# Row maxima whose bias and mask come from the keys-by-queries table as the stationary operand, and stacks without filler rows

### What does this kernel compute?

```python
xn = layernorm(x)
q, k, v = (heads(xn @ W.T) for W in (Wq, Wk, Wv))      # 16 heads of 8 features, 512 tokens
scores = einsum("bhid,bhjd->bhij", q / sqrt(8), k)
dist = clip(i[:, None] - i[None, :], 0, 128)           # i = arange(512)
scores = scores + rel[:, dist]
scores = where(i[:, None] >= i[None, :], scores, -inf)
y = einsum("bhij,bhjd->bhid", softmax(scores), v)
```

### What does the change do?

In `row_max` the operands of the bias and mask matmuls are exchanged. Before, the stationary side was a placed identity and the moving side a bf16 table with queries on the partitions (`biasS`, or `causS` for the second attention), 64 to 256 columns wide. After, the stationary side is a 64 x 128 piece of a table with keys on the partitions (`biasR`, or `causal`), and the moving side is 64 columns of an identity, once for each block of 64 keys that has a bias or a mask. `biasR` is copied, in bf16, by VectorE and ScalarE out of `biasT`, the table that the later scores use, so the second table `rel_s` and the mask `mask_s` are loaded no more. `biasT` is loaded in two halves, its far value is taken off by one VectorE instruction per half and no longer by one ScalarE instruction per head, and its mask is set by GpSimd earlier in the order.

The stacks have 6 pieces for each of 8 features, 48 rows, and no longer 7. Before, the seventh was a row of zeros (queries) or of ones and zeros (keys) which DMAs filled in the scratch. After, the rows of the maxima lie behind the 48 rows of `qst`, against ones that are loaded once into `kst`; only `st` items use these two rows. The list `TURNS`, from which `ORDER` is made, is new in all seven lines; the first of them is shown.

```diff
...
+    "cCcccccCcCcCCCccCcmmmmmCcmmmmmmMMCCCMmmmmmCMMMsCsMMpMmMsMsscmspMssMpMssmpMMpsMMsmmmmpSMpSSmSMMPSSPMm"
...
-BIAS_AT = {("latn", 0): 0, ("k1", 0): 1}
+BIAS_AT = {item: n for n, item in enumerate(i for i in ORDER if i[0] == "xn")}
+COPIED_AT = {("v0", 0): 0, ("q1", 1): 1}
...
-STACKED = len(BLOCKS[0]) + 1
+STACKED = len(BLOCKS[0])
...
+NEAR = [[(0, 0)], [(1, 0), (0, 1)], [(2, 0), (1, 1)], [(3, 0), (2, 1)]]
...
+        def copy_bias(engine, half):
+            engine.wait_ge(sem["bias_exp"], half + 1)
+            i = int(engine is nc.scalar)
+            for key_half in range(2):
+                dst = biasR[64 * i:64 * i + 64, 4 * half:4 * half + 4, key_half]
+                src = biasT[64 * key_half:64 * key_half + 64].rearrange("p (n i) c -> p n i c", i=2)\
+                    [:, 4 * half:4 * half + 4, i]
+                last = engine.activation(dst, src, ACT.Copy) if i else engine.tensor_copy(dst, src)
+            return last
...
+            def load_bias(half):
+                heads = slice(half * H // 2, (half + 1) * H // 2)
+                sp.dma_start(biasT[:, heads], rel_t[:, heads]).then_inc(sem[f"rel{half}_in"], 16)
-            sp.dma_start(mask_in, mask_s).then_inc(sem["rel_s_in"], 16)
-            half = H * 256 // 2
-            sp.dma_start(tab[:, 0:half], rel_s[:, 0:half]).then_inc(sem["rel_s_in"], 16)
             load([(W0, w0)], "w0_in")
-            sp.dma_start(tab[:, half:], rel_s[:, half:]).then_inc(sem["tab_in"], 16)
+            load_bias(0)
-
-            def store_max_rows(a):
-                for n, rows_in in enumerate((max_zeros, max_ones)):
-                    rows_in = rows_in.unsqueeze(1).broadcast_to((H * DH, BATCHES, T))
-                    sp.dma_start(scr[:, a, n, :, STACKED - 1].rearrange("b r t -> r b t"), rows_in)\
-                        .then_inc(sem[f"max_rows{a}"], 16)
-
-            store_max_rows(0)
-            sp.dma_start(biasT[:].rearrange("p h c -> p (h c)"), rel_t).then_inc(sem["rel_t_in"], 16)
+            load_bias(1)
+            for m in mem:
+                for i in range(2):
+                    k0 = 64 * i + ROWS
+                    sp.dma_start(m.kst[k0:k0 + MAX_PARTS].rearrange("p s n t -> p (s n t)"), ones)\
+                        .then_inc(sem["ones"], 16)
...
-                sp.wait_ge(sem[f"max_rows{a}"], 16 * 2)
...
-                    r = 64 * g + STACKED - 1
-                    sp.dma_start(mem[b].qst[r:r + STACKED * (MAX_PARTS - 1) + 1:STACKED, s],
+                    r = 64 * g + ROWS
+                    sp.dma_start(mem[b].qst[r:r + MAX_PARTS, s],
...
-                    if b == 0:
-                        load([(causS, causal_s)], "caus_in")
-                        store_max_rows(1)
-                        store_max_rows(2)
...
-                return t[64 * i:64 * i + ROWS]
+            def stack_of(t, i, rows=ROWS):
+
+                return t[64 * i:64 * i + rows]
...
-                    near = min(256, keys) if a == 0 else 128
-                    for half in range(2):
-                        skip = 64 * half if a == 1 or near == 256 else 0
-                        for i in range(2):
-                            rows = half_rows(i)
-                            table = biasS[rows, 4 * hf + hl // 2, half, 256 - near:] if a == 0 else causS[rows, half]
-                            mm = nc.tensor.matmul(PS[:, place + i, c - near + skip:c], placed[rows, half],
-                                                  table[:, skip:], start=False, stop=(half == 1))
+                    near = NEAR[qt] if a == 0 else NEAR[qt][:1]
+                    for kt, away in near:
+                        for half in range(2):
+                            k0 = c - keys + 128 * kt + 64 * half
+                            for i in range(2):
+                                rows = slice(64 * i, 64 * i + 64)
+                                table = biasR[rows, 4 * hf + hl // 2, half, 128 * away:128 * away + 128] if a == 0 \
+                                    else causal[rows, half]
+                                mm = nc.tensor.matmul(PS[:, place + i, k0:k0 + 64], table,
+                                                      identb[rows, 64 * i:64 * i + 64], start=False,
+                                                      stop=(half == 1 and kt == near[-1][0]))
...
-                                              stack_of(m.kst, i)[:, u % 2, hl // 2, kt * 128:(kt + 1) * 128],
-                                              stack_of(m.qst, i)[:, u % 2, hl // 2, q0:T], start=True, stop=True)
+                                              stack_of(m.kst, i, ROWS + MAX_PARTS)[:, u % 2, hl // 2,
+                                                                                   kt * 128:(kt + 1) * 128],
+                                              stack_of(m.qst, i, ROWS + MAX_PARTS)[:, u % 2, hl // 2, q0:T],
+                                              start=True, stop=True)
...
-                            pe.wait_ge(sem["bias_max"], 1)
+                            pe.wait_ge(sem["bias_max"], 2)
                         elif u == 3:
-                            pe.wait_ge(sem["bias_max"], 2)
-                        elif u == 1:
-                            pe.wait_ge(sem["caus_in"], 16)
+                            pe.wait_ge(sem["bias_max"], 4)
...
+                        if u == 0:
+                            pe.wait_ge(sem["ones"], 16 * 4)
...
+                if item in COPIED_AT:
+                    copy_bias(nc.scalar, COPIED_AT[item]).then_inc(sem["bias_max"], 1)
...
-                    if item in STAGED_IN_PROBS:
-
-                        act.wait_ge(sem["bias_max"], 1)
-                    else:
+                    if item not in STAGED_IN_PROBS:
...
-                elif item in BIAS_AT:
-
-                    act.wait_ge(sem["rel_t_in"], 16)
-                    act.wait_ge(sem["minus_far"], 1)
-                    for h in heads_of(BIAS_AT[item]):
-                        near = biasT[:, h, :]
-                        last = act.activation(near, near, ACT.Identity, bias=minus_far[:, h:h + 1])
-                    last.then_inc(sem["bias_near"], 1)
...
-                        act.wait_ge(sem["bias_max"], 2)
...
-                for n in range(half * H // 4, (half + 1) * H // 4):
-                    last = dve.scalar_tensor_tensor(biasS[:, n].rearrange("p i c -> p (i c)"), tab_pairs[:, n],
-                                                    rel_far[n], mask_in, ALU.subtract, ALU.add)
-                last.then_inc(sem["bias_max"], 1)
-
+                heads = slice(half * H // 2, (half + 1) * H // 2)
+                dve.wait_ge(sem[f"rel{half}_in"], 16)
+                dve.wait_ge(sem["minus_far"], 1)
+                dve.tensor_tensor(biasT[:, heads], biasT[:, heads],
+                                  minus_far[:, heads].unsqueeze(2).broadcast_to((128, H // 2, 256)), ALU.add)\
+                    .then_inc(sem["bias_near"], 1)
             for item in ORDER:
                 kind, b = item[0], item[1]
                 m, e = mem[b], ev[b]
+                if item in COPIED_AT:
+                    copy_bias(nc.vector, COPIED_AT[item]).then_inc(sem["bias_max"], 1)
...
-                    dve.wait_ge(sem["const_in"], 16 * len(CONST))
-                    dve.wait_ge(sem["rel_s_in"], 32)
-                    if b == 1:
-                        dve.wait_ge(sem["tab_in"], 16)
-                    above_far(b)
+                    above_far(BIAS_AT[item])
...
-                elif kind == "latn" and b == 0:
-                    causal_bias(0)
+                elif item in BIAS_AT:
+                    causal_bias(BIAS_AT[item])
...
-                    if item == ("k1", 0):
-                        causal_bias(1)
```

More of the change, by code:

```diff
@@ L94 @@
 TURNS = (
[L95 to L101, removed]
+    "cCcccccCcCcCCCccCcmmmmmCcmmmmmmMMCCCMmmmmmCMMMsCsMMpMmMsMsscmspMssMpMssmpMMpsMMsmmmmpSMpSSmSMMPSSPMm"
+    "sspPmssPmSpmspmsMpSmMSSPmSpSsPmPmmssssMpSpsmSPMpSMmPSSMMSPssMpsPMMsmpsspMSSPMpSmSSSMPPMmsspPmsMspssS"
+    "mpSpPmSSpPcSMcmmPSSmcMSPScPSSPmScPPMMPcMCcCmMdmMCcCdsscsdscssppMssdCpscdspdMsspcMcMppCpddcCcDcCSSDSS"
+    "DSPSCSScPPCDCSSDDccPPPcSScCPcccCDPccCDCCcCcCdCCCcccCcCccmccccmccCcccccddccdCcmdcCcdcmmcmdcccmcdcmcmc"
+    "mccccdmmdccCdccCCccCdcdMccmcdcccdcCccCCCddMmcCCMDCmMDDmCMCCCCCCDCCCCCDCCMCCDCmDMMCmDCCCMCCMsDDMCmCCD"
+    "MCCCCCCmmCDsDsDmsCmCCCCpMCmCDCMpssmDsMpMsDCmsmmCsmpMsmsppsmspMsMpMsSmSMpSMSPSmSPMSSPmSMSPpSSMPPSMSPS"
+    "SMPssMMPsspsMspsPMsMpsspspsMspMsspspSSSpSSPpSSPSPScPSSScSPPSSPSPPPCC"
 )
@@ L207 @@
                  *(f"weights{n}" for n in range(PLACES_OF_WEIGHTS)), "masked", "minus_far", "bias_near", "dve",
-                 "pool", "const_in", "w0_in", "w1_in", "rope_in", "max_rows0", "max_rows1", "max_rows2", "caus_in",
-                 "rel_s_in", "tab_in", "rel_t_in", "moe0_in", "layer1_in", "built", "cleared",
-                 "bias_max", "bias_exp"]
```

(40 more changed lines are left out.)

### What did one profiled run look like?

How to read it: one execution, slowest core, us unless ns; L and a number is a source line. 1 busy time by engine, 2 the same in 40 slices (tenths; PEclk the granted TensorE clock), 3 DMA queues, 4 the chain that set the end, 5 groups by cost and what they waited for, 6 DMA issues and landing times.

```text
span 547.2 us, 8110 instructions; the slowest of 8 cores (540.7 to 547.2 us)
## 1 busy us (share of the span) xinstructions
PE 451.5 (83%) x2890; PEld 190.8 (35%) x2890; DVE 325.0 (59%) x587; ACT 262.5 (48%) x395; POOL 139.3 (25%) x230
## 2 busy tenths in 40 slices
PE   3457657578778979999999976999999998799882
PEld 3333333333333434434433443433333332222221
DVE  3534668877866545665254637476757666866222
ACT  2355233136587754444244433532122455689981
POOL 4245760001044332100000326265324322000011
PEclk9956776667999979999999966999999999989996
DMA  8968737930140300000000017477235100000000
GB/s 230 291 172 247 187 107 221 311 69 2 44 97 1 70 1 1 3 0 1 3 0 0 1 38 183 118 224 193 58 98 175 42 0 0 4 1 1 2 20 20
DMA packets 34000, 44.31 MB, mean 81 GB/s; under 512 B 3556, under 2 KB 28136, under 8 KB 32936
## 3 DMA queue, kind: packets, MB, share of 16 engines
q1 hardware_dynamic: 32904, 43.27, 28.3%
q10 hardware_dynamic: 1056, 0.52, 0.3%
HBM read 33.49 MB, written 11.67 MB: 83 GB/s over the span
## 4 chain that ended last, share of the span: by engine, by line
PE 54%; ACT 8%; DVE 7%; issue 4%; DMA 2%; POOL 1%; SPq 0%; ACTq 0%; POOLq 0%; DVEq 0%
PE PS L614 10%; PE PS L734 5%; PE PS L746 5%; ACT probs L932 5%; PE PS L590 5%; PE PS L798 5%; PE PS L799 4%; PE PS L809 4%; PE PS L566 4%; PE PS L547 2%; DVE nmax L1108 2%; PE PS L701 2%; PE PS L542 1%; PE PS L735 1%; PE PS L578 1%
## 5 line engine op out<-in xcount | busy, mean ns | idle before, releaser
L1108 DVE TENSOR_REDUCE nmax<-PS 128x2 f32<-128x1024 f32 (+3 forms) x152 | 172.8, 1162 | 50.4 <-PE PS L578 32.4
L932 ACT ACTIVATE probs<-PS 128x1024 f32<-128x1024 f32 (+1 forms) x160 | 143.1, 943 | 75.7 <-DVE PS L1125 38.7
L566 PE MATMUL PS<-kst,qst 56*128 56x512 bf16 (+3 forms) x384 | 67.7, 359 | 18.6 <-ACT probs L932 10.7
L590 PE MATMUL PS<-qst,kst 56*128 56x512 bf16 (+3 forms) x384 | 56.0, 343 | 13.4 <-ACT probs L932 9.2
L614 PE MATMUL PS<-probs,vb 128*9 128x512 f32 (+3 forms) x512 | 55.9, 525 | 3.9 <-ACT probs L932 2.6
L1317 POOL TENSOR_TENSOR st<-st,const 128x4 f32<-128x4 f32 x38 | 24.7, 655 | 128.7 <-ACT zb L945 82.8
L1125 DVE TENSOR_TENSOR PS<-PS,biasT 128x512 f32<-128x512 f32 x64 | 37.3, 625 | 24.6 <-PE PS L590 23.1
L1425 POOL TENSOR_SCALAR_AFFINE_SELECT probs<-probs 128x256 f32<-128x256 f32 x64 | 25.3, 407 | 96.2 <-ACT probs L932 95.7
L566 PEld LDWEIGHTS PS<-kst,qst 56*128 56x128 bf16 x384 | 19.9, 100 | 65.5 <-issue 27.0
L1442 POOL TENSOR_TENSOR t<-t,biasT 128x512 f32<-128x512 f32 x22 | 28.0, 1275 | 47.2 <-DVE t L1286 30.3
L590 PEld LDWEIGHTS PS<-qst,kst 56*128 56x128 bf16 x384 | 16.0, 97 | 65.9 <-issue 29.5
(11 more groups left out here) (251 smaller groups left out, 603.8 us busy)
## 6 DMA issues: line engine op xcount, KB each, us to landing
biasT<-scratch_weights SPq DMA_DIRECT2D x64, 128.0 KB, 3.3
qst<-scratch_parts SPq DMA_DIRECT2D x24, 224.0 KB
kst<-scratch_parts SPq DMA_DIRECT2D x24, 224.0 KB
probs<-in_rel_s SPq DMA_DIRECT2D x2, 1024.0 KB, 9.4
biasT<-in_rel_t SPq DMA_DIRECT2D x1, 2048.0 KB, 21.1
scratch_parts<-q SPq DMA_DIRECT2D x5, 384.0 KB, 3.6
scratch_parts<-k SPq DMA_DIRECT2D x5, 384.0 KB, 3.5
scratch_parts<-q SPq DMA_DIRECT2D x5, 256.0 KB, 2.4
```

Source lines behind the costliest of these rows:

```text
L566: mm = nc.tensor.matmul(PS[:, place + i, c - keys:c], stack_of(m.qst, i)[:, s, hl // 2, qt * 128:(qt + 1) * 128], stack_of(m.kst, i)[:, s, ...
L590: mm = nc.tensor.matmul(PS[:, ring + i, c:c + T - q0], stack_of(m.kst, i)[:, u % 2, hl // 2, kt * 128:(kt + 1) * 128], stack_of(m.qst, i)[ ...
L932: act.activation(probs[:, n % 4, :, 0:w], PS[:, r:r + 2, 0:w], ACT.Exp, scale=1.0 if a == 0 else RSQ8).then_inc(free, 2)
L1108: dve.tensor_reduce(m.nmax[:, s, qt].rearrange("p (n i) -> p i n", i=2) [:, :, heads[0] // 2:heads[-1] // 2 + 1], PS[:, place:place + 2, 0 ...
```

### How long did it take before?

| | before |
|---|---|
| median of 3 runs | 550.2 us (548.39 to 551.94) |
| profiled execution, its own time | 548.94 us |
| its span on the slowest core (others 540.7 to 546.2) | 547.2 us |
| TensorE matmul busy | 451.5 us, 83% |
| VectorE busy | 325.0 us, 59% |
| ScalarE busy | 262.5 us, 48% |
| GpSimd busy | 139.3 us, 25% |
| share of the DMA engines, 0 to 20, 20 to 40, 40 to 60 us | 0.85, 0.73, 0.88 |
| TensorE busy and granted clock, 20 to 40 us | 8.34 of 20 us, 0.66 |
| TensorE busy and granted clock, 100 to 120 us | 14.62 of 20 us, 0.57 |
| TensorE busy and granted clock, 140 to 200 us | 49.55 of 60 us, 1.00 |
| TensorE busy and granted clock, 250 to 300 us | 50.00 of 50 us, 1.00 |

### What was predicted before the run?

Bounds: the full DMA queue at the start, then to about 200 us maxima and exponentials sharing TensorE, VectorE and ScalarE, none full. Sum: 550 - 7 (start) - 5 (columns) = 538 us, between 526 and 550.

### Did it help?

New time over old: 0.9652, so faster.

| | before | after |
|---|---|---|
| median | 549.35 us (548.39 to 551.94) | 530.74 us (529.68 to 531.66) |
| ratio of after to before, 95% interval | | 0.9652 (0.9584 to 0.972) |
| profiled execution, its own time | 548.94 us | 531.55 us |
| span on the slowest core | 547.2 us | 529.2 us |
| span, median of the eight cores | 542.5 us | 523.2 us |

The kernel became 18.6 us faster. TensorE's busy time did not fall: what fell is the time in which it stood still, from 95.7 to 77.0 us (span less busy time).

The account below looks back on a forecast made before the run.

Parts of the forecast that it names:

- 7 us off the start: Start of the kernel: about 15 us less DMA time, against a longer chain to the bias, saves 7 us.
- 5 us off TensorE: Maxima on TensorE: some 15,400 fewer columns, 6 us at full clock, 12 at half; 5 us reach the end.
- rival: TensorE: 192 more short matmuls at about 0.1 us add 19 us, new order gives nothing; about 560 us, chance 0.08.
- The first stack is late because the one DMA queue is full: Start: parts ready by 22 us, first stack issued only at 34.72, maxima begin at 46.90, because the queue is full.
- the longer chain to the bias: Start, a cost: load, subtract, mask, two copies of about 2 us each, ahead of the low parts on VectorE.
- Short matmuls are paid by columns: Maxima on TensorE: six short causal matmuls pass in 0.26 us, so 64 columns seem still paid by columns.
- VectorE 3 us more, ScalarE 16 instructions less: Engine loads across the change: VectorE gains about 3 us, ScalarE loses 16 instructions.
- the 2 us assumed: Chain to the bias at the start: two copies, forecast at about 2 us each.

### Why was the prediction right in its range and wrong in its reasons?

The forecast was 538 us, between 526 and 550; measured were 530.74 us, from 549.35. Direction and range held. The sum behind it, 7 us off the start and 5 us off TensorE, did not, and that the time fell into the range was luck: the gain came from a term that the sum did not have.

**The main cause is the new order of the items, which the sum valued at nothing.** With the old order put back and everything else of the change kept, the kernel took 550.5 us, no faster than before; with the new order alone in the old kernel it took 532.6 us. That is the step that failed: the prediction named the order only in its rival ("the new order nothing") and gave it no term. It works in two places above all. By the time that the last row maximum or exponential of the first 92 items (of 668) had ended, the order by itself had brought 4.2 us. In the traces, projections of the second sequence no longer stand between the maxima of the first, and the second sequence's second attention is prepared ahead of the first sequence's transposed maxima and not behind them, where ScalarE had waited 9.17 us; these two were not tried one by one. At the layer change it starts layer 1 of the first sequence while the last up projections of the second are still to come, so that the routing chain on VectorE has matmuls beside it: the gap between the last up projection and the first shared-expert matmul of layer 1 falls from 21 to 10 us, and the granted clock in it rises from 0.77 to 1.00 (slowest cores). Exchanging just the 47 items of this stretch cost 7.1 us in the new order and gained 5.8 us in the old one. The rest of the order was not taken apart by runs. It is not all gain: the traces show some 5 us more won between items 361 and 469, and 3 to 5 us lost again from there to the end.

The page "Perfetto Trace Analysis" of the Trainium skill, section "Optimization Strategy", says that where the most-contended engine changes over time, interleaving the regimes may help besides optimizing within each. This trace agrees: a stretch bound by VectorE's chain was laid under one bound by TensorE, and TensorE's busy share in the gap rose from 16.65 of 22 us to 8.99 of 10.

**"The first stack is late because the one DMA queue is full; 7 us off the start."** The first half is true: with less to move, the stack was issued at 25.36 us, 9.4 us earlier. What follows from it is not: the first maxima began at 46.59 us against 46.90, since in both kernels TensorE came to them only after the key projection of the second attention, which waited for the latent. A late transfer was taken for the cause of a late start, and the in-order list of the engine that uses it was not looked at. What the queue does set is another landing. With the removed transfers put back into the changed kernel, which took 534.3 us, 3.6 us more, VectorE waited 9.60 us for the first half of the bias table and not 1.61, the first sequence's low parts behind it came 3.1 us later, and so did all that hangs on them, the first maxima too (50.04 us). So the longer chain to the bias, which the prediction named as a cost, needs the empty queue that it counted as a gain. With the new order alone and the old transfers the first maxima were not late; there ScalarE waited 7.62 us for the first sequence's key parts to land, against 3.00 us with less to move. In the old order that work stood behind the maxima and not behind a DMA, and the lighter transfers gained nothing (550.5 us).

**"Short matmuls are paid by columns; 5 us reach the end."** The first part held. From one bias maximum to the next it was 0.42 us at half clock (granted clock 0.50) and no longer 0.58, and 64 columns with their own weight load cost about what their columns do: the rival, 0.1 us for each of 192 more matmuls, is refuted by ten matmuls in 0.24 us at full clock. The second part was mis-sized, 5 us forecast and none measured: with the wide moving side put back the kernel took 528.4 us against 530.7, its interval within the other's. The bias and mask matmuls did take 35.6 us of TensorE and not 42.5, but its whole busy time was 447.0 us with them and 445.8 with the wide ones (medians of the eight cores): the other matmuls took longer, at a granted clock of 0.91 and not 0.93. That the exchange lowers the clock is what all eight kernels timed suggest, 0.90 to 0.91 in the five with 64-column moving sides and 0.92 to 0.93 in the three with wide ones; by what it does so was not tried. The prediction took the clock as given. Maxima also wait for VectorE or ScalarE to free a bank (0.25 and 1.04 us before two of them); how much of the saving would have ended there was not separated.

The page "TensorE: Matmul & The Clock Gate" of the Trainium skill, section "Wait — 56ns, not 53.3ns?", says that matmuls never start less than about 25 ns apart however few columns they have. Here this holds within a group of rows, where the 64-column ones start 28 to 34 ns apart at full clock, and not across the two groups, the upper and the lower 64 rows that the matmuls use in turn: there they start as little as 1 to 5 ns apart, and six causal ones passed in 0.12 us, 20 ns each; the measurement decides.

**VectorE 3 us more, ScalarE 16 instructions less.** VectorE's busy time rose by 0.7 us only; the bias copies took 1.38 and 1.35 us on it (2.12 us on ScalarE), against the 2 us assumed. ScalarE has 12 instructions less, since four copies came in for the 16, and 2.2 us less to do. With the old order the rest of the change was 1.7 us behind the kernel before after the first 92 items; whether the copies ahead of the first sequence's low parts are the reason was not tried.

### What carries over to other kernels?

Where every engine works through a fixed list, a changed list is a change like any other: look for the stretches in which the busiest engine stands still while another goes through a chain of short instructions, and ask whether the new list puts work of the other stream beside it. Before crediting an earlier transfer, look at what stands ahead of its user in the user's own queue. A saving of columns is not yet a saving of busy time: compare the engine's whole busy time and its granted clock, and not the changed instructions alone.

### What did the runs show that was not expected?

- Which wait comes last at one place, ScalarE's start on the second sequence's second attention, changed with the order: a list order in the kernel before (9.17 us of ScalarE's idle time, ended by TensorE), a landing in the new order (7.62 us with the old transfers, 3.00 us with less to move, both ended by the DMA). Lighter transfers and the rest without the new order gave 550.5 us (before 549.4), the order without them 532.6, both 530.7; the last two are not apart by their intervals.
- 704 matmuls of 64 columns in place of 512 of 64 to 256, each with a weight load of its own, took less of TensorE, but left its whole busy time as it was (452.2 against 451.5 us on the slowest cores), at a lower granted clock.
